# Retention and causal attention of a decoder block: scores by row groups of 32, value blocks padded with zeros, masks added in PSUM, the causal division on GpSimd

### What does this kernel compute?

```python
# retention (first sublayer), per sequence b and head h; q and k are L2-normed per head
log_l  = cum_log[..., :, None] - cum_log[..., None, :]     # cumsum over tokens of log(alpha + 1e-8)
l_mat  = where(causal, exp(log_l), 0.0)
scores = einsum('bhid,bhjd->bhij', q, k) * l_mat
out    = einsum('bhij,bhjd->bhid', scores, v)              # then RMS norm, gate, output projection
# causal attention (fourth sublayer); q and k are rotated (rope)
scores  = einsum('bhqd,bhkd->bhqk', q, k) / sqrt(8)
pattern = softmax(where(causal_mask, finfo.min, scores))
out     = einsum('bhqk,bhkd->bhqd', pattern, v) @ wo.T
```

### What was edited?

In both sublayers the operand that GpSimd spreads keeps only the four heads of a row group, 4 copies wide instead of 16, and the scores are made by 8 matmuls over 32 rows each (four row groups, two sequences) into four banks. The values of all tokens are projected ahead of the pipeline. ScalarE copies each head's own 8 columns into a block that is otherwise zero, and the sums of the heads of a group are accumulated in PSUM over these blocks: 32 matmuls of 56 columns each in retention. The mask is laid in PSUM by a float32r matmul of the identity with a mask, ahead of the triangular matmul (retention) or of the scores (causal). In retention VectorE keeps the decay operand and the product with the scores, and ScalarE takes over the copies out. In causal attention VectorE takes the maximum straight from PSUM and subtracts it there, GpSimd divides, the odd and the even heads are summed in separate banks, ScalarE copies the one out and VectorE adds the other; the pipeline has one stage more, and the score tiles are four deep instead of two. In the diff "..." marks what is cut; nearly all removed lines are left out, since the functions above show them.

```diff
+    out["hide_later"] = np.where(p[:, None] % 64 <= i[None], 0.0, HIDE)
...
+def own_columns(blocks, first):
+    return blocks[:, :, first:first + D].rearrange("p m (j r) -> p m j r", r=32)[:, :, :, 0:DH]
...
+        for p in range(PAIRS):
+            if p == 0:
+                pe.wait_ge(limited, CH - 1)
+            if p == 8:
+                pe.wait_ge(scaled, CH - 1)
+            for k in range(2):
+                mm = nc.tensor.matmul(g.bank((2, 3, 0, 1)[p // 4])[64 * k:64 * k + L, (p % 4) * D:(p % 4 + 1) * D],
+                                      g.xn[:, (2 * p + k) * L:(2 * p + k + 1) * L], g.w["Wv"][:], start=True, stop=True)
+            if p % 4 == 3:
+                mm.then_inc(v_made, 1)
...
+        for u in range(2):
+            nc.gpsimd.memset(vm[u][:], 0.0).then_inc(cleared, 1)
+        nc.gpsimd.tensor_copy(unit[:], c_["ident"]).then_inc(cleared, 1)
+        nc.gpsimd.tensor_copy(hidden[:].rearrange("p (h i) -> p h i", i=L), spread(c_["hide_later"], 1, CW // L)).then_inc(cleared, 1)
+        pool.wait_ge(cleared, 4)
...
+                q = qt[:, bass.ds(p * (2 * L), 2 * L)].rearrange("p (k i) -> p k i", k=2)
+                spreadq.inc(nc.gpsimd.tensor_tensor(qb[u][:], spread(q, 2, HG), head_mask4(c_, 2), ALU.mult))
...
                 exped.wait(pe, p - 1)
                 for k in range(2):
...
+                    nc.tensor.matmul(g.ps[:, 4 + k, 0:CW], unit[:], hidden[:], start=True, stop=False)
+                dmade.wait(pe, p)
+                for k in range(2):
+                    mm = nc.tensor.matmul(g.ps[:, 4 + k, 0:CW], c_["after"], dm[u][:, 8 * k:8 * k + 8, :], start=False, stop=True)
                 d_out.inc(mm)
+            if outputs:
+                q = p - 2
+                weighed.wait(pe, q)
+                v_copied.wait(pe, q)
+                own.wait(pe, q - 1)
...
+                for m in range(HG):
+                    for k in range(2):
+                        for j in range(G):
+                            mm = nc.tensor.matmul(g.ps[32 * j:32 * j + 32, 6 + k, 0:L],
+                                                  vm[u][64 * k:64 * k + L, m * D + 32 * j:m * D + 32 * j + 32],
+                                                  pp[u][64 * k:64 * k + L, HG * j + m, :], start=(m == 0), stop=(m == HG - 1))
+                pved.inc(mm)
+            if scores:
                 spreadq.wait(pe, p)
+                parted.wait(pe, p)
                 weighed.wait(pe, p - 1)
...
                 for k in range(2):
                     for j in range(G):
...
+                        mm = nc.tensor.matmul(g.ps[64 * k:64 * k + L, j, 0:HG * L], kp[u][32 * j:32 * j + 32, k * L:k * L + L],
+                                              qb[u][32 * j:32 * j + 32, k], start=True, stop=True)
+                scored.inc(mm)
...
+        give(act, v_copied, exped, parted, own)
+        for n in range(4):
+            act.wait_ge(v_made, n + 1)
+            nc.scalar.copy(va[:, 4 * n:4 * n + 4, :], g.bank((2, 3, 0, 1)[n])[:, 0:4 * D].rearrange("p (a d) -> p a d", d=D)).then_inc(v_all, 1)
+        act.wait_ge(v_all, 4)
...
         def slot(p, u, h, scores, sums, outputs):
             if scores:
...
+                scored.wait(act, p - 2)
+                parted.inc(nc.scalar.copy(kp[u][:], kt[:, bass.ds(p * (2 * L), 2 * L)]))
+            if sums:
+                q = p - 1
+                pved.wait(act, q - 2)
+                by_head = va[:].rearrange("p a d -> p (a d)")[:, bass.ds(q * D, D)].rearrange("p (j m e) -> p m j e", j=G, m=HG)
+                v_copied.inc(nc.scalar.copy(own_columns(vm[1 - u][:].rearrange("p (m x) -> p m x", m=HG), 0), by_head))
+            if scores:
                 d_out.wait(act, p)
                 weighed.wait(act, p - 2)
...
+                exped.inc(nc.scalar.activation(ee[u][:].rearrange("p (n h) i -> p n (h i)", n=2), g.ps[:, 4:6, 0:CW], ACT.Exp))
+            if outputs:
+                q = p - 2
+                pved.wait(act, q)
+                own.inc(nc.scalar.copy(ot[:, bass.ds(q * (2 * L), 2 * L)].rearrange("p (k i) -> p k i", k=2), g.ps[:, 6:8, 0:L]))
...
                 scored.wait(dve, q)
                 pved.wait(dve, q - 2)
...
+                weighed.inc(nc.vector.tensor_tensor(pp[1 - u][:].rearrange("p (n h) i -> p n (h i)", n=G), g.ps[:, 0:G, 0:HG * L],
+                                                    ee[1 - u][:].rearrange("p (n h) i -> p n (h i)", n=G), ALU.mult))
...
+                if n >= 2 and n % 2 == 0:
+                    for b in range(4 * (n - 2), 4 * n):
+                        if b % 4 == 0 and b >= 16:
+                            pe.wait_ge(v_kept, b // 4 - 3)
+                        for v in range(2):
+                            mm = nc.tensor.matmul(g.bank(4 + b // 4 % 4)[64 * v:64 * v + L, (b % 4) * D:(b % 4 + 1) * D],
+                                                  g.xn[:, b * L:(b + 1) * L], g.w["RwvT"][:], start=True, stop=True)
+                        if b % 4 == 3:
+                            mm.then_inc(v_made, 1)
...
+        nc.gpsimd.tensor_copy(hidden4[:].rearrange("p (h i) -> p h i", h=HG), spread(c_["hide"], 1, HG)).then_inc(laid, 1)
...
+        for n in range(8):
+            act.wait_ge(v_made, n + 1)
+            nc.scalar.copy(va[:, 4 * n:4 * n + 4, :], g.bank(4 + n % 4)[:, 0:4 * D].rearrange("p (b d) -> p b d", d=D)).then_inc(v_kept, 1)
+        act.wait_ge(v_kept, 8)
...
+                k = kt[:, bass.ds(p * (2 * L), 2 * L)].rearrange("p (k i) -> p k i", k=2)
+                spreadk.inc(nc.gpsimd.tensor_tensor(kb[u][:], spread(k, 2, HG), head_mask4(c_, 2), ALU.mult))
+            if sums:
+                q, v = p - 2, (w + 2) % 4
+                summed.wait(pool, q)
+                p_turned.wait(pool, q - 2)
+                divided.inc(nc.gpsimd.tensor_tensor(pp[u][:, :, 0:L], ss[v][:], spread(st[:, v, 2, :], 2, L), ALU.mult))
...
+        def slot(p, u, w, scores, weights, sums, outputs):
             if scores:
+                centred.wait(pe, p - 1)
+                for j in range(G):
+                    nc.tensor.matmul(g.ps[:, j, 0:HG * L], unit[:], hidden4[:], start=True, stop=False)
                 spreadk.wait(pe, p)
                 parted.wait(pe, p)
...
+                for k in range(2):
+                    for j in range(G):
+                        mm = nc.tensor.matmul(g.ps[64 * k:64 * k + L, j, 0:HG * L], part[u][32 * j:32 * j + 32, k * L:k * L + L],
+                                              kb[u][32 * j:32 * j + 32, k], start=False, stop=True)
                 scored.inc(mm)
+            if outputs:
+                q = p - 3
+                p_copied.wait(pe, q)
+                v_copied.wait(pe, q)
+                own.wait(pe, q - 1)
+                even_out.wait(pe, q - 1)
...
+                for k in range(2):
+                    for a in range(2):
+                        for j in range(G):
+                            for v in range(2):
+                                x = k * 2 * (D + 2 * DH) + a * D + 32 * j
+                                mm = nc.tensor.matmul(g.bank(6 + v)[32 * j:32 * j + 32, k * L:(k + 1) * L],
+                                                      vm[1 - u][64 * v:64 * v + L, x:x + 32],
+                                                      pt[64 * v:64 * v + L, 2 * j + a, 64 * k:64 * k + L], start=(a == 0), stop=(a == 1))
+                pved.inc(mm)
             if sums:
                 q = p - 2
                 divided.wait(pe, q)
                 p_copied.wait(pe, q - 1)
                 for n in range(H // 2):
...
+                    mm = nc.tensor.transpose(g.bank(4 + n // 4)[:, (n % 4) * 128:(n % 4) * 128 + 128],
                                              pp[u][:, 2 * n:2 * n + 2, :].rearrange("p h j -> p (h j)"), c_["ident"])
                 p_turned.inc(mm)
+        staged4(pe, PAIRS, slot)
+    @block.scalar
+    def _(act):
+        give(act, parted, v_copied, exped, p_copied, even_out)
+        def slot(p, u, w, scores, weights, sums, outputs):
             if scores:
...
+                scored.wait(act, p - 2)
+                parted.inc(nc.scalar.copy(part[u][:], qt[:, bass.ds(p * (2 * L), 2 * L)]))
             if sums:
                 q = p - 2
...
+                pved.wait(act, q - 2)
+                by_head = va[:].rearrange("p b d -> p (b d)")[:, bass.ds(q * (2 * D), 2 * D)].rearrange("p (m j v e) -> p m j v e", j=G, v=2, e=DH)
+                blocks = vm[u][:].rearrange("p (m x) -> p m x", m=4)
+                for v in range(2):
+                    half = slice(64 * v, 64 * v + L)
+                    v_copied.inc(nc.scalar.copy(own_columns(blocks, DH * v)[half], by_head[half, :, :, v]))
             if sums:
                 q = p - 2
                 p_turned.wait(act, q)
                 pved.wait(act, q - 1)
...
+                p_copied.inc(nc.scalar.copy(pt[:].rearrange("p (a n) i -> p a (n i)", a=2), g.ps[:, 4:6, :]))
             if scores:
...
```

(96 more changed lines are left out.)

161 lines of the change are left out of this document (38 added, 123 removed).

### Where does the old version spend its time?

The page is one execution under the profiler, slowest core; times in us unless marked ns, Lnnn a source line. Parts: engine busy times, 40 slices in busy tenths (PEclk is TensorE's granted clock), DMA queues, the critical chain, the costliest instruction groups (busy, mean ns, idle before and its releaser), DMA issues. The chain is left out here.

```text
span 1850.6 us, 43148 instructions
## 1 busy us (share of the span) xinstructions
PE 1601.3 (87%) x15260; PEld 1189.1 (64%) x15260; DVE 1285.3 (69%) x1971; ACT 862.9 (47%) x1262; POOL 760.7 (41%) x753
## 2 busy tenths in 40 slices
PE   4687698859999966765999999999999999749998
PEld 2222366639999923434777777777777777448887
DVE  2596254537878759957777777777777777349998
ACT  2224233322222224333666666666666666425444
POOL 0592000027787729812333333333333332038876
PEclk8899799979999989878999999999999999859999
DMA  2000788412121000026655555555555554021211
GB/s 67 1 0 0 199 235 237 128 43 87 38 74 55 2 1 1 0 58 145 143 136 133 133 133 134 134 134 134 135 134 135 133 134 102 1 75 53 74 62 40
DMA packets 52306, 169.53 MB, mean 92 GB/s; under 512 B 12514, under 2 KB 23650, under 8 KB 52243
## 3 DMA queue, kind: packets, MB, share of 16 engines
q1 hardware_dynamic: 49938, 156.42, 33.8%
q10 hardware_dynamic: 2304, 12.29, 2.3%
HBM read 91.15 MB, written 1.04 MB: 50 GB/s over the span
## 5 line engine op out<-in xcount | busy, mean ns | idle before, releaser
L1573 DVE TENSOR_REDUCE hat_tops<-banks 128x1 f32<-128x500 f32 x672 | 447.9, 677 | 133.0 <-PE banks L1367 132.7
L1474 ACT ACTIVATE hat_pb<-banks 125x896 f32<-125x896 f32 x384 | 331.2, 916 | 145.6 <-PE banks L1386 144.3
L1367 PE MATMUL banks<-hat_kh,hat_qm 128*128 128x500 f32 x672 | 311.7, 465 | 19.0 <-DVE hat_tops L1573 17.4
L1519 POOL TENSOR_TENSOR hat_kl<-hat_kf,hat_kh 128x500 fp32r<-128x500 f32 x96 | 121.1, 1262 | 486.5 <-DMA hat_k<-hat_kh 296.4
L1386 PEld LDWEIGHTS banks<-hat_q,hat_k 128*125 128x125 f32 x1536 | 218.7, 188 | 39.5 <-issue 24.4
L1386 PE MATMUL banks<-hat_q,hat_k 128*125 128x224 f32 x1536 | 236.0, 276 | 5.4 <-issue 4.4
L1377 PE MATMUL banks<-hat_pb,hat_vs 125*27 125x168 f32 (+1 forms) x6144 | 186.3, 262 | 0.1
L1377 PEld LDWEIGHTS banks<-hat_pb,hat_vs 125*27 125x27 f32 (+1 forms) x6144 | 135.6, 98 | 72.9 <-ACT hat_pb L1474 39.0
L1367 PEld LDWEIGHTS banks<-hat_kh,hat_qm 128*128 128x128 f32 x672 | 128.2, 191 | 63.6 <-DVE hat_tops L1573 45.1
L1022 ACT ACTIVATE ffn_rg<-banks 128x448 f32<-128x448 f32 x128 | 69.7, 545 | 168.9 <-PE banks L981 168.9
L1667 POOL CAST moe_hh<-moe_hf 128x448 fp32r<-128x448 f32 x144 | 115.9, 823 | 64.0 <-ACT moe_hf L1726 63.9
(11 more groups left out here) (259 smaller groups left out, 3198.1 us busy)
## 6 DMA issues: line engine op xcount, KB each, us to landing
hat_k<-hat_kh SPq DMA_DIRECT2D x256, 187.5 KB, 4.7
hat_ct<-ctxT SPq DMA_DIRECT2D x32, 750.0 KB, 6.1
hat_k<-hat_kl SPq DMA_DIRECT2D x128, 187.5 KB, 4.5
ctx_cx<-ctx SPq DMA_DIRECT2D x32, 672.0 KB
ctx_cd<-ctxT ACTq DMA_DIRECT2D x16, 750.0 KB, 8.9
moe_cb<-all_expert_weights SPq DMA_DIRECT2D x9, 896.0 KB, 4.7
ffn_cb<-all_expert_weights SPq DMA_DIRECT2D x8, 896.0 KB, 4.6
moe_raw<-Mw SPq DMA_DIRECT2D x18, 256.0 KB, 5.0
```

The costliest lines, as they stand in the source:

```text
L1367: peak_out.inc(nc.tensor.matmul(g.bank(PK + m % 2)[:, 0:SB], qm[u][:].rearrange("p h i -> p (h i)")[:, r * 128:r * 128 + 128], kh[u][:, c ...
L1474: exped.inc(nc.scalar.activation(pb[t % 4][:].rearrange("p (n i) -> p n i", n=2), g.ps[0:SW, 2 * (t % 2):2 * (t % 2) + 2, 0:2 * QW], ACT.E ...
L1519: k_low.inc(nc.gpsimd.tensor_tensor(kl[:, cols], kf[:, cols], kh[u][:, cols].bitcast(F32), ALU.subtract))
L1573: peaked.inc(v.tensor_reduce(tops[:, r, n:n + 1], g.bank(PK + m % 2)[:, 0:SB], AX_X, ALU.max))
```

### What were the times without the change?

| | before |
|---|---|
| time, median of 3 runs | 1854.69 us (1846.52 to 1855.25) |
| time of the profiled execution | 1852.36 us |
| span of the profiled execution | 1850.6 us |
| TensorE busy | 1601.3 us (87%) |
| VectorE busy | 1285.3 us (69%) |
| ScalarE busy | 862.9 us (47%) |
| GpSimd busy | 760.7 us (41%) |
| retention pipeline, first spread on GpSimd to last reduction on VectorE | 65.3 to 159.2 us of the span |
| masking of its sums on VectorE, first and last start (16 slots) | 82.6 and 157.5 us |
| causal pipeline, first spread on GpSimd to last reduction on VectorE | 684.0 to 801.5 us of the span |
| its last reduction of a slot on VectorE, first and last start (16 slots) | 707.0 and 800.5 us |

### What was expected?

VectorE was taken to bound both pipelines. Savings of 19 us in retention and 15 us in causal attention, 34 together, gave 1854.7 - 34, about 1821 us, with 1800 to 1843 us to hold it 8 times in 10.

### What happened to the run time?

Run time went down by 2.3%.

The changed kernel takes 1809.8 us (median of 4 runs, 1805.2 to 1812.0) against 1852.6 us before (4 runs, 1846.5 to 1855.3). The ratio is 0.977, with a 95% interval of 0.975 to 0.979: faster by 42.8 us. The range of the forecast, 1800 to 1843 us, holds it; 34 us had been forecast.

What follows compares the result with a forecast made beforehand.

Steps and rivals of the forecast that it cites:

- VectorE bounds both pipelines: Kernel before: VectorE busy 78 of 82 us in retention's steady stretch and 94 of 102 us in the causal one.
- TensorE paces retention after, 4.0 us a slot: Retention: with two VectorE passes left and a smaller GpSimd spread, TensorE sets a slot of about 4.0 us instead of 5.0.
- The slot of the loop: Retention's pipeline: the shorter slot saves some 16 us over the pipeline.
- The fill: Start of retention's pipeline: a shorter fill about pays for the value projection ahead of it.
- Row groups run side by side: Retention's new scores: matmuls over 32 rows overlap, so the scores take 0.6 us a slot.
- The slower case that hung on this: 32-row matmuls do not overlap: retention 5.8, causal 6.8 us a slot, about 1885 us; slower by over 0.5% given 0.04.
- The causal pipeline becomes a ring through the engines at 5.1 us a slot: Causal attention: a chain through TensorE, ScalarE and VectorE sets about 5.1 us a slot against 6.2, saving 17 us over 16 slots.
- The value projection ahead of causal attention costs about 5 us: Block ahead of the causal pipeline: the value projection makes it TensorE's, about 5 us longer.
- the drain and the faster first spread: Ends of the causal pipeline: one more stage of drain is offset by a faster first spread.

### Why the prediction came out right, and where it was wrong

**What made the kernel faster.** Retention did, with 34.4 us when it was changed alone, and the main cause is that VectorE has two passes a slot there instead of five. Two things add up. On top of the changed kernel each was undone by itself, and both together. In the rows VectorE's three passes (the mask after the exponential, the masking of the sums, their addition) are out or back. In the columns GpSimd spreads over 4 heads and the scores are made by row groups of 32, or it spreads over 16 heads and the scores run over 128 rows:

| retention | small spread, scores by row groups | wide spread, 128-row scores |
|---|---|---|
| VectorE without the three passes | 1809.8 us, slot 3.15 us | 1828.2 us, slot 4.16 us |
| VectorE with them | 1837.3 us, slot 4.84 us | 1854.8 us, slot 5.70 us |

VectorE's passes (the mask and the reduction moved onto TensorE) are worth 27.5 us beside the small spread and 26.6 us beside the wide one. The small spread with the row-group scores is worth 18.4 and 17.5 us. In the row with the passes TensorE runs the sums over the values behind the next scores, as it did before. With the sums left ahead of them the passes cost more, 1858.3 us and a slot of 6.27 us: VectorE then waits in each slot for sums that wait for it, a ring that neither kernel has.

These last two prices are alike, but they have different sources. Without the three passes TensorE sets the slot, and the 128-row scores make its steady slot 1.09 us longer (4.52 against 3.43 us): they take 1.72 us instead of 0.63. With the passes VectorE sets it, and the wide spread makes a steady slot 1.46 us longer (6.24 against 4.78 us): the mask pass takes 2.58 us instead of 1.09.

**"VectorE bounds both pipelines", in retention: right, but a tenth of its slot came from GpSimd.** In the kernel before, one slot of VectorE and GpSimd reads:

```profile
100.53 1.45 DVE L451 TENSOR_TENSOR ret_dm<-ret_decay,constants 128x896 f32<-128x896 f32 x1
...
100.98 1.23 POOL L387 COPY ret_part<-ret_xk 128x224 f32 x1
101.90 1.25 DVE L455 TENSOR_TENSOR ret_ee<-ret_ee,constants 128x896 f32<-128x896 f32 x1
102.17 4.17 POOL L385 TENSOR_TENSOR ret_qb<-ret_qt,constants 128x896 f32<-128x896 f32 x2
...
103.19 1.09 DVE L459 TENSOR_TENSOR ret_pp<-banks,ret_ee 128x896 f32<-128x896 f32 x1
104.19 0.61 DVE L465 TENSOR_TENSOR ret_om<-banks,constants 128x448 f32<-128x448 f32 x1
...
104.96 0.96 DVE L468 TENSOR_REDUCE ret_ot<-ret_om 128x448 f32 x1 [0.15 <-DVE ret_om L465]
105.84 1.45 DVE L451 TENSOR_TENSOR ret_dm<-ret_decay,constants 128x896 f32<-128x896 f32 x1
```

The slot is 5.31 us (100.53 to 105.84), and VectorE has no gap in it but 0.15 us. With the small spread and the same five passes the slot is 4.78 us. The 0.53 us between them lie in two passes whose inputs are all in SBUF: the decay operand (L451) takes 1.45 us instead of 1.08 and the mask pass (L455) 1.25 instead of 1.09, while the product that reads PSUM takes 1.09 us in every kernel.

GpSimd looks full as well, busy for 50.00 us of the 50 from 90 to 140 us. But it was stretched in its turn: a spread over 16 heads takes 1.68 us at its least and 2.1 on average here, the copy L387 0.37 us at its least and 1.23 here. At their least its three operations make 3.7 us of the 5.3. So GpSimd slowed the slot through VectorE's passes and didn't bound it by itself: where it stood still for 1.6 us a slot (both things undone together), the slot was 6.24 us and VectorE had no gap but 0.15 us.

The Trainium skill, page "SBUF — State Buffer", section "SBUF: two separate sides", says that VectorE, with two inputs in SBUF, and GpSimd take one pair of ports as an exclusive lock, the later of the two waiting. The traces agree: the mask pass of 1.09 us became 2.58 us beside two spreads that took 4.61. The forecast had no term for this.

**TensorE paces retention after, 4.0 us a slot: right engine, wrong size.** It is busy 34.0 of 34 us. But the slot is 3.43 us in the steady part and 3.15 on average. The forecast added up the busy times of four groups: 1.9 us for the triangular matmul, 1.0 for the sums, 0.7 for the mask and 0.6 for the scores. That is 4.2 us, written as about 4.0. From start to start they take 1.60, 0.76, 0.51 and 0.56. About 0.36 us of the excess are overlapping records, counted twice; most of the rest came from means that hold slower instructions: the first slot of the kernel before, where the triangular matmul took 3.23 us instead of 1.77 (granted clock 0.66 from 66 to 78 us), and for the sums the causal stage, at a granted clock of 0.90. It also set this steady slot against the average of 5.0 us, where a steady slot before took 5.31. The slot of the loop is the term that was mis-sized most: 16 us forecast and 27.7 measured.

The fill was said to pay about for the projection of the values, with some 3 us over. From the first spread to the first pair's output it saved 7.9 us. The start of the first spread is no measure of the projection's cost: the same retention code began at 62.6, 66.4 and 68.3 us in three kernels, and the old one at 65.3.

**Row groups run side by side: right.** Sixteen instructions over 32 rows take 0.63 us, as forecast; the 128-row scores took 1.72 us. The slower case that hung on this, about 1885 us, did not come.

**The causal pipeline becomes a ring through the engines at 5.1 us a slot: a ring, but a longer one than forecast, and slowed by the clock.** The forecast had the sums, the transposes, the copy of the turned weights, the exponential, the even copy and VectorE's addition, which releases the next sums. It left out two links: the copy of the next queries, which stands behind the even copy on ScalarE, and the scores that wait for it (TensorE waits 20.6 us of 69 for that copy). Its other terms were too large by about as much, and at the full clock the ring takes 4.91 us; so the 5.1 was near by luck. And the granted clock of the stretch fell from 0.90 to 0.67. At the lower level (1.2 GHz, not 2.4) the three TensorE links take 1.55 us more and a slot is 6.46 us. On average a slot took 5.6 us: 9.4 us saved where 17 had been forecast.

With the query copy moved one slot ahead and nothing else changed, the two links left the ring, and the sums waited for VectorE's addition, as forecast. The slot fell to 4.6 us on average, the clock rose to 0.91 and the kernel took 1791.5 us, 18.2 us less. At the full clock the shorter ring gives 0.3 us of a slot (4.91 against 4.61), some 5 us over the loop by this estimate, which rests on one slot at the full clock without the edit. At granted clocks near 0.7 it gives 0.4 to 0.5 us (slots of 5.96 to 6.15 us against 5.59 and 5.63). A slot fell by 1.0 us on average, so more than half of that went with the clock.

**The value projection ahead of causal attention costs about 5 us: right.** That block is 5.7 us longer. The whole sublayer gives 7 us where 15 were forecast. Of those 15 some 3 had no term: 17 for the loop less 5 for the projection are 12, and the drain and the faster first spread were called even.

So 42.8 us against 34 is an error of +16 us in retention (35 against 19) and of -8 us in causal attention, partly cancelled: that the total came so near owes something to luck.

**What stays open.** The kernel with both things undone has a retention 9.4 us longer than the kernel before (195.5 against 186.1 us to the stage behind it), though its values are projected ahead and GpSimd has one copy less. Its steady slot is 0.93 us longer, and that is the stretch: the decay operand and the mask pass take 1.08 and 2.58 us there, 1.45 and 1.25 before. GpSimd waits for the scores at each slot in that kernel (14.7 us in 50), and its spreads lie under the mask pass; whether this timing is the reason was not tried. The two things are therefore measured from the changed kernel, not from the one before. The spread and the row-group scores were only undone together, and the small spread was not tried in the kernel before by itself. No run took the causal change apart, and why the clock fell in the causal stage was not isolated either.

### What carries over to other kernels?

An engine without idle time need not be the bound: GpSimd's records filled the whole stretch, yet its three operations at their least make 3.7 us of a slot of 5.3, and the rest was stretch beside VectorE. Look at what an instruction takes when the other engine is light. Undo two parts of a change one by one and together: here they were worth 27 and 18 us in either order, and the traces then showed that the second was paid by TensorE in one kernel and by VectorE in another. Add up a pipelined engine's slot from start to start, not from busy times, which count the overlaps twice. Before moving work onto a lightly used engine, follow its queue in order: one copy of 0.3 us behind the wrong instruction on ScalarE, busy 45% of the stretch, cost 18 us in all, with the clock that went with it.

### What did the runs show of the hardware?

- A VectorE pass with both inputs in SBUF was stretched by a GpSimd pass at the same time, from 1.08 to 1.72 us (the decay operand beside the wide spread) and from 1.09 to 2.58 us (the mask pass). GpSimd was stretched too: a spread over 16 heads from 1.68 us to 2.1 on average, a copy of 128 x 224 values from 0.37 to 1.23 us. On VectorE a pass that reads one input from PSUM stayed at 1.09 us in all kernels.
- The causal stage ran at a granted clock of 0.67 with TensorE recorded busy in 49 of 69 us, and at 0.91 with 35.4 of 53, though that is the smaller share. Records at the lower clock are longer (the transposes of a slot 1.97 us against 1.09), so the busy share is no measure of how well the engine is fed.
- The mask matmul in float32r, 448 columns, took 0.25 us a piece from start to start (0.51 for two), the float32 one of the same size 0.80 (1.60 for two).
